# BitNet's down products per pair of token tiles as seven half products, with the operand sums made on GpSimd

## What was changed

A pair of token tiles a and b has 256 rows; the 4096 inner activations and the 1024 outputs are cut in halves too. Its down product is then a two by two block product of half products of 128 rows, 2048 inner and 512 outputs, eight before and seven of the Strassen form now. Each half product is 16 matrix products of 512 columns. Five of the seven need a sum or a difference of two activation blocks of 128 by 2048 (`MIX`, made on GpSimd for each pair by `d_combine`), and six need a sum or a difference of weight blocks or one of them alone in a new layout; five sums of weights are made once on GpSimd, chunk by chunk, during the gate and up stage, and three of the results go through HBM. VectorE takes apart and adds the seven results in pieces of 512 columns (`d_pair`), ScalarE copies the first result and does the normalization and the store of the output (`e_norm`), GpSimd keeps the root (`e_root`). The transposed loads, the residual loads and the quantization of tile 15 are in another order.

```diff
-    s_wd8 = at(R_W2, "d_wd8", [128, 32 * DM], F8)
+    s_qb = row(R_W2, "d_qb", 4, 16 * 512, F8, 8 * KB) + row(R_W1, "d_qbl", 3, 16 * 512, F8, 8 * KB)
+    s_wdt = row(R_D, "d_wdt", 2, 5 * 512, F8, 2560)
...
-    s_x2t = row(R_D, "d_x2t", 2, DM, F32, 4 * KB)
-    s_hr = row(R_W2 + 48 * KB, "d_hra", 2, INNER, BF16, 8 * KB) + row(R_W1, "d_hrb", 2, INNER, BF16, 8 * KB)
+    s_x2t = row(R_D, "d_x2t", 2, DM, F32, 4 * KB) + row(R_D + 30 * KB, "d_x2u", 2, DM, F32, 4 * KB)
+    s_hr = row(R_W2 + 48 * KB, "d_hra", 2, INNER, BF16, 8 * KB) + row(R_W1 + 24 * KB, "d_hrb", 2, INNER, BF16, 8 * KB)
+    s_am = [[at(R_D + 38 * KB, "d_am0", [128, 2048], BF16)] + row(R_W1 + 40 * KB, "d_amr", 4, 2048, BF16, 4 * KB),
+            row(R_V, "d_amv", 5, 2048, BF16, 4 * KB)]
...
-    p_d = [None, ps("p_d1", [128, 1024], F32, stD)]
+    p_da = [ps(f"p_da{i}", [128, 512], F32, stD) for i in range(2)]
     p_u = [ps(f"p_u{i}", [128, 512], F32, stD) for i in range(2)]
-    p_d[0] = ps("p_d0", [128, 1024], F32, stD)
+    p_db = [ps(f"p_db{i}", [128, 512], F32, stD) for i in range(2)]
+    p_q = [p_db + p_da, p_g + p_u]
...
+    WD_ORDER = [i // 2 + 16 * (i % 2) for i in range(32)]
+
+
+    MIX = ((0, 0, 1, 1, ALU.add), (1, 0, 1, 1, ALU.add), (0, 0, 0, 1, ALU.add),
+           (1, 0, 0, 0, ALU.subtract), (0, 1, 1, 1, ALU.subtract))
+
+    DOWN = ((0, ("b", 1), 0, True), (1, ("a", 0), 1, True), (2, 0, 2, True), (0, 1, 3, False),
+            (1, 2, 4, False), (2, 3, 5, False), (3, 4, 6, True))
...
-        def d_down(t):
...
+        def d_down(p):
+            bank = p_q[p % 2]
+            for i, (u, left, right, fresh) in enumerate(DOWN):
+                if i == 0:
+                    pe.wait_ge(hr_ld[(2 * p + 1) % 4], 16 * (p // 2 + 1))
+                    if p == 0:
+                        pe.wait_ge(d_mix, 5 * 16)
+                    elif p == 1:
+                        pe.wait_ge(d_h, 128)
+                    else:
+                        pe.wait_ge(e_c, 10 * (p - 1))
+                elif i == 1:
+                    pe.wait_ge(hr_ld[2 * p % 4], 16 * (p // 2 + 1))
+                else:
+                    pe.wait_ge(d_cb, 5 * p + i - 1)
+                if i == 3:
+                    pe.wait_ge(e_u, p + 1)
+                elif i in (4, 5):
+                    pe.wait_ge(e_c, 10 * p + i - 3)
+                if p == 0 and i >= 4:
+                    pe.wait_ge(wp_ld[i - 4], 48)
+                if i < 2:
+                    side, half = left
+                    src = s_hr[(2 * p + (side == "b")) % 4][:, half * 2048:(half + 1) * 2048]
+                else:
+                    src = s_am[p % 2][left][:]
+                for k in range(16):
+                    mm = pe.matmul(bank[u][:], src[:, k * 128:(k + 1) * 128],
+                                   s_qb[right][:, k * 512:(k + 1) * 512], start=(fresh and k == 0),
+                                   stop=(k == 15), skip_group_check=True)
+                mm.then_inc(d_dn, 1)
...
-        for t in range(NT):
-            d_down(t)
+        for p in range(NT // 2):
+            d_down(p)
...
-            n = NWQ + i
-            ws, out = s_wsd[n % 3], s_wd8[:, i * DM:(i + 1) * DM]
+            n, ch = NWQ + i, WD_ORDER[i]
+            ws, k = s_wsd[n % 3], ch % 16
+            mix = s_wdt[k % 2]
             v.wait_ge(q_ld[n % 3], 16 * (n // 3 + 1))
-            chained(v.tensor_scalar(out, ws[:], s_whalf[:, 5:6], None, ALU.is_lt, saturate=False))
-            v.scalar_tensor_tensor(out, ws[:], s_whalf[:, 4:5], out, ALU.is_gt,
-                                   ALU.subtract, saturate=False).then_inc(q_3, 1)
+            if ch >= 16:
+                out = mix[:, 512:1536]
+                chained(v.tensor_scalar(out, ws[:], s_whalf[:, 5:6], None, ALU.is_lt, saturate=False))
+                v.scalar_tensor_tensor(out, ws[:], s_whalf[:, 4:5], out, ALU.is_gt,
+                                       ALU.subtract, saturate=False).then_inc(q_3, 1)
+                return
+            if k >= 2:
+                v.wait_ge(q_st[k % 2], NWQ * 4 + 16 * (k // 2))
+            out, part = s_qb[3][:, k * 512:(k + 1) * 512], ws[:, 0:512]
+            chained(v.tensor_scalar(out, part, s_whalf[:, 5:6], None, ALU.is_lt, saturate=False))
+            dv.inc(v.scalar_tensor_tensor(out, part, s_whalf[:, 4:5], out, ALU.is_gt, ALU.subtract,
+                                          saturate=False))
+            out, part = mix[:, 0:512], ws[:, 512:1024]
+            chained(v.tensor_scalar(out, part, s_whalf[:, 5:6], None, ALU.is_lt, saturate=False))
+            v.scalar_tensor_tensor(out, part, s_whalf[:, 4:5], out, ALU.is_gt, ALU.subtract,
+                                   saturate=False).then_inc(q_3, 1)
...
-        def d_y(i):
...
+        def e_stat(t, h):
+            return v.bn_stats(s_bn2[t % 2][:, 6 * h:6 * h + 6], s_y[t % 4][:, h * 512:(h + 1) * 512])
+
+        def e_mean(t, m):
+            mv = s_mv[:, 4 * (m % 4):4 * (m % 4) + 4]
+            if m >= 4:
+                v.wait_ge(e_n, m - 3)
+            chained(v.bn_aggr(mv[:, 0:2], s_bn2[t % 2][:]))
+            v.tensor_scalar(mv[:, 1:2], mv[:, 1:2], LNEPS, None, ALU.add).then_inc(c_var, 1)
+
+        def d_pair(p):
+            a, b, n = 2 * p, 2 * p + 1, 10 * p
+            U, V, X, Z = p_q[p % 2]
+            s4, lo, hi = s_s4[p % 2], slice(0, 512), slice(512, 1024)
+            ya, yb, xa, xb = s_y[a % 4], s_y[b % 4], s_x2t[a % 4], s_x2t[b % 4]
+            ca, cb = s_cbd[:, a:a + 1], s_cbd[:, b:b + 1]
+
+            def row_ready(t):
+                v.wait_ge(row_ld[t % 4], 16 * ((4, 3, 3, 3)[t % 4] + t // 4 + 1))
+                if p >= 2:
+                    v.wait_ge(row_st[t % 4], 16 * ((4, 3, 3, 3)[t % 4] + t // 4))
+
+            if p == 0:
+                d_quant(NT - 1, 0)
+            v.wait_ge(d_dn, 7 * p + 2)
+            v.wait_ge(e_u, p + 1)
+            v.tensor_add(s4[:], s4[:], V[:]).then_inc(e_c, 1)
+            if p == 0:
+                d_quant(NT - 1, 1)
+            v.wait_ge(d_dn, 7 * p + 3)
+            v.wait_ge(e_c, n + 1)
+            row_ready(a)
+            v.tensor_add(ya[:, lo], s4[:], X[:]).then_inc(e_c, 1)
+            if p == 0:
+                d_quant(NT - 1, 2)
+            v.wait_ge(d_dn, 7 * p + 4)
+            row_ready(b)
+            v.scalar_tensor_tensor(yb[:, lo], U[:], cb, xb[:, lo], ALU.mult, ALU.add).then_inc(e_c, 1)
+            v.tensor_sub(yb[:, hi], s4[:], U[:]).then_inc(e_c, 1)
+            v.wait_ge(e_c, n + 4)
+            v.scalar_tensor_tensor(yb[:, hi], yb[:, hi], cb, xb[:, hi], ALU.mult, ALU.add).then_inc(e_c, 1)
+            dv.inc(e_stat(b, 0))
+            if p == 0:
+                d_quant(NT - 1, 3)
+            v.wait_ge(d_dn, 7 * p + 5)
+            v.scalar_tensor_tensor(ya[:, hi], V[:], ca, xa[:, hi], ALU.mult, ALU.add).then_inc(e_c, 1)
+            v.tensor_sub(ya[:, lo], ya[:, lo], V[:]).then_inc(e_c, 1)
+            v.wait_ge(e_c, n + 7)
+            v.scalar_tensor_tensor(ya[:, lo], ya[:, lo], ca, xa[:, lo], ALU.mult, ALU.add).then_inc(e_c, 1)
+            dv.inc(e_stat(a, 1))
+            v.wait_ge(d_dn, 7 * p + 6)
+            v.wait_ge(e_c, n + 5)
+            v.scalar_tensor_tensor(yb[:, hi], X[:], cb, yb[:, hi], ALU.mult, ALU.add).then_inc(e_c, 1)
+            v.wait_ge(e_c, n + 9)
+            chained(e_stat(b, 1))
+            e_mean(b, a)
+            v.wait_ge(d_dn, 7 * p + 7)
+            v.wait_ge(e_c, n + 8)
+            v.scalar_tensor_tensor(ya[:, lo], Z[:], ca, ya[:, lo], ALU.mult, ALU.add).then_inc(e_c, 1)
+            v.wait_ge(e_c, n + 10)
+            chained(e_stat(a, 0))
+            e_mean(a, b)
...
-        for q in range(4):
-            d_quant(NT - 1, q)
         chained(v.tensor_scalar(s_cbd[:], s_cbd[:], s_wcol[:, 0:1], None, ALU.mult))
-        for i in range(NT):
-            d_y(i)
-            d_norm(i)
+        for p in range(NT // 2):
+            d_pair(p)
...
+        def e_norm(m):
+            t, mv = m ^ 1, s_mv[:, 4 * (m % 4):4 * (m % 4) + 4]
+            a.wait_ge(c_rs, NT + m + 1)
+            a.activation(s_y[t % 4][:], s_y[t % 4][:], AF.Identity, scale=mv[:, 2:3],
+                         bias=mv[:, 3:4]).then_inc(e_n, 1)
+            a.wait_ge(e_n, m + 1)
+            a.dma_start(out=rows(out_t, t), in_=s_y[t % 4][:]).then_inc(row_st[t % 4], 16)
+
+        a.wait_ge(d_h, 128)
+        for p in range(NT // 2):
+            a.wait_ge(d_dn, 7 * p + 1)
+            if p >= 2:
+                a.wait_ge(e_c, 10 * (p - 2) + 4)
+            a.activation(s_s4[p % 2][:], p_q[p % 2][0][:], AF.Copy).then_inc(e_u, 1)
+            e_norm(2 * p)
+            e_norm(2 * p + 1)
...
-        def d_load_x2(i):
-            if i >= 2:
-                sp.wait_ge(e_y, i - 1)
-            sp.dma_start(out=s_x2t[i % 2][:], in_=rows(scr_x2, i)).then_inc(dx_ld[i % 2], 16)
+        def d_load_x2(t):
+            if t >= 4:
+                sp.wait_ge(e_c, 10 * (t // 2 - 1))
```

(132 more changed lines are left out.)

24 lines of the change are left out of this document (3 added, 21 removed).

## What the kernel has to compute

```python
def _weight_quant(w):
    scale = 1.0 / jnp.clip(jnp.mean(jnp.abs(w)), 1e-05)
    wq = jnp.clip(jnp.round(w * scale), -1.0, 1.0) / scale
    ...
def _act_quant(x):
    scale = 127.0 / jnp.clip(jnp.max(jnp.abs(x), axis=-1, keepdims=True), 1e-05)
    xq = jnp.clip(jnp.round(x * scale), -128.0, 127.0) / scale
    ...
def _bitlinear(x, w):
    return jnp.einsum('bsi,oi->bso', _act_quant(x), _weight_quant(w))
gate = jax.nn.silu(_bitlinear(x, w_gate))
up = _bitlinear(x, w_up)
return _bitlinear(gate * up, w_down)
...
# x is [8, 2048, 1024] f32; w_gate, w_up are [4096, 1024], w_down is [1024, 4096]
x = _layernorm(x + attention_layer(x))      # projections, RoPE, causal softmax, W1, GELU, W2
x = _layernorm(x + ffn(x))                  # the BitNet layer above
```

## Baseline

| | before |
|---|---|
| time, median of 3 runs | 1689.89 us (1682.18 to 1691.39) |
| profiled execution, its own time | 1680.61 us |
| its span, slowest core (all cores 1665.0 to 1679.0) | 1679.0 us |
| TensorE busy | 1587.8 us (95%) |
| VectorE busy | 1018.3 us (61%) |
| ScalarE busy | 596.0 us (35%) |
| GpSimd busy | 260.2 us (15%) |
| first down product to the end of the last | 1442.2 to 1663.2 us |

### Its profile

The page is one execution under the profiler, slowest core; times in us unless marked ns, Lnnn a source line. Parts: engine busy times, 40 slices in busy tenths (PEclk is TensorE's granted clock), DMA queues, the critical chain, the costliest instruction groups (busy, mean ns, idle before and its releaser), DMA issues.

```text
span 1679.0 us, 27450 instructions; the slowest of 8 cores (1665.0 to 1679.0 us)
## 1 busy us (share of the span) xinstructions
PE 1587.8 (95%) x9414; PEld 723.7 (43%) x9414; DVE 1018.3 (61%) x1519; ACT 596.0 (35%) x744; POOL 260.2 (15%) x412
## 2 busy tenths in 40 slices
PE   3899999998999999997999999989999999999996
PEld 2344444443444444443444444434444444444442
DVE  5756667655567368657585255646688888422222
ACT  5657777886841324412203124432111112000000
POOL 3222222344333112111111010000000000000000
PEclk9999999999999999998999999999999999999998
DMA  9325645527698898995845744482143332587641
GB/s 262 88 75 152 183 134 157 116 68 182 139 224 242 188 295 287 310 205 174 240 146 162 254 138 148 157 183 99 69 126 119 126 114 76 149 177 151 150 126 51
DMA packets 176516, 270.39 MB, mean 161 GB/s; under 512 B 105974, under 2 KB 122358, under 8 KB 174076
## 3 DMA queue, kind: packets, MB, share of 16 engines
q1 hardware_dynamic: 148700, 170.04, 36.6%
q0 software_dynamic: 15584, 54.54, 13.5%
q10 hardware_dynamic: 12096, 44.05, 8.3%
HBM read 203.56 MB, written 66.07 MB: 161 GB/s over the span
## 4 chain that ended last, share of the span: by engine, by line
PE 72%; DVE 10%; DMA 6%; issue 5%; ACT 2%; POOL 2%; SPq 1%; DVEq 0%; POOLq 0%; ACTq 0%
PE p_d L829 13%; PE p_g L814 12%; PE p_u L814 12%; PE p_h L748 8%; PE p_mlp L799 7%; PE p_pj L587 6%; PE p_st L699 4%; PE p_ac L728 4%; PE p_pj L601 2%; DMA c_wst<-wgt 2%; ACT b_pt L1292 2%; DMA c_wst<-wdt 1%; PE p_pj L654 1%; SPq L1468 1%; POOL b_pt L1655 1%
## 5 line engine op out<-in xcount | busy, mean ns | idle before, releaser
L1292 ACT ACTIVATE b_pt<-p_st,a_bneg 128x1024 bf16<-128x1024 f32 (+1 forms) x288 | 294.4, 1066 | 91.8 <-PE p_ac L728 59.5
L814 PE MATMUL p_g<-d_wg,d_xqt 128*128 128x512 fp8e4 x1024 | 243.4, 381 | 7.0 <-DVE d_h L1157 7.0
L814 PE MATMUL p_u<-d_wu,d_xqt 128*128 128x512 fp8e4 x1024 | 241.9, 379 | 0.0
L748 PE MATMUL p_h<-c_xn2t,c_w1b 128*128 128x512 bf16 x1024 | 226.4, 382 | 2.4 <-DVEq L1023 2.4
L799 PE MATMUL p_mlp<-c_w2b,c_h1t 128*128 128x512 bf16 x1024 | 223.6, 379 | 0.0
L1383 ACT ACTIVATE d_sg<-p_g,g_dcg 128x512 f32<-128x512 f32 x128 | 88.0, 688 | 310.6 <-PE p_g L814 291.7
L1299 ACT ACTIVATE c_h1t<-p_h,c_cols 128x512 bf16<-128x512 f32 x128 | 87.9, 687 | 246.4 <-PE p_h L748 241.2
L1157 DVE SCALAR_TENSOR_TENSOR d_h<-p_u,g_dcu,d_sg 128x512 f32<-128x512 f32 x128 | 96.0, 750 | 100.3 <-PE p_u L814 74.7
L814 PEld LDWEIGHTS p_g<-d_wg,d_xqt 128*128 128x128 bf16 x1024 | 100.2, 98 | 129.4 <-issue 10.7
L748 PEld LDWEIGHTS p_h<-c_xn2t,c_w1b 128*128 128x128 bf16 x1024 | 100.8, 99 | 125.4 <-issue 8.7
L814 PEld LDWEIGHTS p_u<-d_wu,d_xqt 128*128 128x128 bf16 x1024 | 100.2, 98 | 121.0 <-issue 0.4
(11 more groups left out here) (147 smaller groups left out, 1623.5 us busy)
## 6 DMA issues: line engine op xcount, KB each, us to landing
a_wst<-wgt SPq DMA_DIRECT2D x32, 512.0 KB, 4.4
c_wst<-wgt SPq DMA_DIRECT2D x32, 512.0 KB, 7.4
c_wmc<-wut ACTq DMA_DIRECT2D x32, 512.0 KB, 7.1
c_wst<-wut SPq DMA_DIRECT2D x32, 512.0 KB, 5.2
c_wst<-wdt ACTq DMA_DIRECT2D x32, 512.0 KB, 3.5
scr_hq<-d_hq SPq DMA_DIRECT2D x16, 1024.0 KB, 3.9
d_wsd<-wdt SPq DMA_DIRECT2D x32, 512.0 KB, 3.5
scr_qk<-a_rope SPq DMA_DIRECT2D x64, 128.0 KB, 2.4
```

Source lines behind the costliest of these rows:

```text
L748: mm = pe.matmul(p_h[n % 2][:], s_w1b[:, w0:w0 + 128], s_xn2t[:].rearrange("p (q k n) -> p q k n", q=4, k=8)[:, :, k, :], start=(k == 0), ...
L814: mm = pe.matmul(p[n % 2][:], s_xqt[t % 4][:, k * 128:(k + 1) * 128], w8[:, k * INNER + oc * 512:k * INNER + (oc + 1) * 512], start=(k == ...
L1292: a.activation(s_pt[n % 4][:].rearrange("p (s q) -> p s q", s=2)[:, :, lo:512], p_st[n % 2][:].rearrange("p (s q) -> p s q", s=2)[:, :, lo ...
```

## Forecast, written ahead of the run

It took TensorE to bound the down stage, in steady state after the change too. 1689.9 - 27.6 saved + 12 for the start + 1 for weight sums gave about 1675 us; predicted 1676, 1662 to 1698 in 8 of 10 cases.

## On the chip

New time over old: 1.0179, so slower.

| | before | after |
|---|---|---|
| time, median | 1690.64 us (1682.18 to 1695.67, 4 runs) | 1723.15 us (1712.01 to 1728.1, 4 runs) |
| ratio to before, 95% interval | | 1.0179 (1.0149 to 1.0209) |
| profiled execution, its own time | 1680.61 us | 1722.02 us |
| median span of the 8 cores | 1674.3 us | 1709.6 us |
| TensorE / VectorE / GpSimd busy | 1587.8 / 1018.3 / 260.2 us | 1574.3 / 1131.2 / 539.1 us |

The account below looks back on a forecast made before the run.

Parts of the forecast that it names:

- 13 given back: Losses set against the saving: 12 us of waits at the down stage's start, 1 us for weight sums beside VectorE.
- That TensorE sets the end of the down stage and 128 fewer products save 27.6 us: Down stage: TensorE runs 1024 products without a gap, 0.216 us each, so removing 128 saves 27.6 us.
- That the five sums of a pair fit beside its products in steady state: Down stage: GpSimd's five sums of 3.85 us and two roots take about 21.5 us, under TensorE's 24.2 a pair.
- That the weight sums beside a busy VectorE cost about 1 us: Making the weight sums beside a busy VectorE may cost 1 us more.
- That the start of the down stage costs 12 us: Pairs 0 and 1: two waits, for residual rows and ScalarE's copy, cost about 12 us together, the first shifting into the second.
- the residual rows behind the transposes: Pair 0: residual rows queue behind two transposes taking 12.09 us to issue; 5 us of waiting expected.
- ScalarE's copy behind the roots: Pair 1's fourth product needs a copy queued behind pair 0's normalization; ready about 47 us, wanted at 34.5.
- the 42 and 47 forecast: Pair 1's five sums end about 42 us after the down stage begins, ScalarE's copy about 47.
- The way to the other side that it named: GpSimd's wide sums slow to 5.5 us beside VectorE, nearly 30 us a pair, about 1715 us; slower by over 0.5%: 0.15.
- That the tail stays: After the last product, the tail stays as it was.

Follow-up runs that it names:

- the one order tried: Changed kernel with tile 15's scaling and quantization on ScalarE, plus four residual loads of pairs 0 and 1 issued ahead of two transposes: down stage 226.6 to 234.3 us.

## Review

### Why the prediction was wrong

The prediction was 1676 us, 1662 to 1698, from 27.6 us saved and 13 given back; the change took 1723.15 us, 1.0179 (1.0149 to 1.0209) times the kernel before.

**The main cause.** GpSimd's new sums hold up VectorE's instructions that scale, round or compare a block of the on-chip memory (SBUF) or combine two operands there; the maximum over 1024 columns and the instructions with an operand in PSUM kept their time. With the 80 weight sums cut to 8 columns the gate and up stage took 443.3 to 447.1 us, against 466.3 with them and 442.6 to 451.2 before the change. That is about 22 us. With the 40 activation sums cut to 16 columns the down stage took 205.5 to 210.2 us, against 227.4 to 240.4: 26 us less in the median, with the sums' own time gone too. With all sums at full width, and VectorE's scaling and tile 15's quantization moved to ScalarE, it was 18 us less. So the sums cost some 40 to 48 us, more than the 27.6 us that the seven products save.

**That TensorE sets the end of the down stage and 128 fewer products save 27.6 us.** Right: from pair 2's fourth product at 1576 us the products ran without a gap to 1712.6 us, and where no full-width activation sums ran the stage came to 205.5 to 210.2 us, 11 to 15 under the 220.8 of before.

**That the five sums of a pair fit beside its products in steady state.** Right: a wide sum took 4.06 us, and 4.25 in the mean, for 3.85 estimated, and TensorE didn't wait for one from pair 3 on. That the estimate came so near is partly luck: it took the mean of the 256-column sums, 0.81 us, where most of them took 0.66 to 0.68 us, and a line from 0.68 through 1.24 us at 512 columns would have given 4.6 us.

**That the weight sums beside a busy VectorE cost about 1 us.** This is the step that failed first: with VectorE's pieces they cost 22.3 us. VectorE was busy 43.4 to 44.3 of each 50 us between 1200 and 1400 us before the change, so what it is held beyond its idle time reaches TensorE. 80 sums added to the kernel before, their results unused, cost 9 us; with the change's shorter VectorE pieces too, 21 us. The pieces alone, with the sums cut to 8 columns, cost about 0.5 us. VectorE's busy time in the stage accounts for it: 329.9 us before, 338.0 with the pieces alone, 349.1 with the sums alone, 361.5 with both, 364.9 with the change. About 10 us of the increase disappear in VectorE's idle time (an estimate from the two runs with full-width sums), and all that is added beyond them lengthens the stage.

**That the start of the down stage costs 12 us.** Mis-sized: the stage went from 220.8 to 233.2 us in the median, so with 27.6 us saved the start cost 40. The prediction had two waits there, the residual rows behind the transposes and ScalarE's copy behind the roots, 12 us together. Both exist in the change, with 3.0 us for the row and 14.1 us for the copy on the slowest core (5.1 in pair 1, 9.0 in pair 2): pair 1's sums ended 50.6 us after the stage began and its copy 59.5 us, for the 42 and 47 forecast, among other things because the fifth of these sums waited 4.9 us for tile 15's rows. It had no wait for VectorE itself, which is the largest, 11.3 us there and up to 27.3 us on another core. VectorE's scaling instruction, over 16 numbers, took 19.04 us on seven cores and 35.03 on the eighth for 0.23 before, until GpSimd's four (or eight) sums in a row were over, and what stands behind it (the first sum of results, tile 15's rows, the transposes for pair 2) came later too. With that instruction and tile 15's quantization moved to ScalarE, and every sum kept, the stage fell to 209.2 to 220.3 us, and the copy was waited for 6.6 us at most. Some of the 40 us is the clock: after a wait of 11.3 us 16 products took 5.88 us for 3.45, in a stretch whose mean granted clock was 0.69 of 2.4 GHz: part of it ran at the lower level, 1.2 GHz.

**The way to the other side that it named** was GpSimd slowed by VectorE, to 5.5 us a sum. The holding went mostly in the other direction: GpSimd's wide sums kept their 4.06 to 4.25 us, the weight sums took up to 1.54 us for 1.08, and VectorE lost. The question "does the added engine have time" had been put to the wrong one of the two.

**That the tail stays.** Wrong too, in the other sense: it went from 16.2 to 8.3 us. The timeline of before and then of after:

```profile
1669.03 0.57 POOL L1737 DMA_DIRECT2D out<-d_y  x1 [1.63 <-DVE d_y L1207]
```

```profile
1713.61 0.69 DVE L1235 BATCH_NORM_STATS2 g_bn<-d_yu 128x6 f32<-128x512 f32 x1
...
1717.48 0.34 ACTq L1479 DMA_DIRECT2D out<-d_yu  x1
```

Before, the last store was issued by GpSimd at 1669.03 and the span ended 10.0 us later. After, ScalarE issued it at 1717.48 and the span ended 3.0 us later; the rest of the gain, about 1 us, lies between the last product and the issue, where VectorE's work is of half the width. No run moved the store alone, so the share of the issuing engine is read from the two traces and not tested.

**What stays open.** How much of the down stage's remaining 12 to 17 us could be had by another order of its loads: the one order tried made it longer. How far each of VectorE's held instructions in the down stage counts by itself: the scaling and tile 15's work were only moved together, and a core where the scaling was held 35.03 us had the same stage, 231.0 us, as one with 19.04. And the profiled cores of the change begin the gate and up stage 6.5 us later in the median, which the kernel before with sums added only after that point showed in part (987.4 to 1018.0 us, median 996.6 for 992.1); nothing was run to find what varies there.

### What to carry to other kernels

Before giving work to an idle GpSimd, list the VectorE instructions that will run beside it and mark those that scale, round or compare from SBUF to SBUF or read two SBUF operands: here they could be held while several of GpSimd's instructions ran back to back, however short they were themselves. Add what they lose to VectorE's busy time and compare it with the idle time that VectorE has: what exceeds it is the price. Giving VectorE's small instructions in that stretch to ScalarE helped here, and instructions with an operand in PSUM were not held; GpSimd instructions that are shorter, or spaced, were not tried at the same amount of work. And a stage that starts with a burst of loads has a price of its own that its steady state doesn't show.

### What the runs showed of the hardware

- A VectorE instruction over 16 columns took 0.23 us alone (in the kernel before), 0.53 beside the issue of a DMA by GpSimd (it ended as the issue did), and 19.04 or 35.03 us beside GpSimd's sums of 4.06 us with DMA issues between them. It was not let in between any two of these sums, four in a row at 19.04 us and eight at 35.03, where a rounding of 1024 columns on the same core later was (3.95 us).
- VectorE's instructions with one operand in PSUM kept their time beside the same sums: 0.68 us for the sum of two results (128x512), 0.75 for the product of gate and up.
- GpSimd's sum of 2048 bf16 columns took 4.06 us, or 2.0 ns a column, where 512 columns took 1.24 us, 2.4 ns a column; a sum of 512 fp8 columns took 1.08 to 1.54 us.
- Three blocks of 1024 KB, read from HBM in pieces of 512 bytes while transposes ran, landed 13.6 to 29.2 us after their issue in the median of a core in the change (15.9 on the slowest), 11.0 and 25.1 on the slowest cores of two other runs. Two transposes of one pair took 10.0 to 41.5 us to issue; they took over 34 us on every core in the run that issued four residual rows just ahead of them.
